# One variance and one power for the double norms of a decoder's first and third layer

## The diff under test

The second norm's scale is worked out from the variance of x alone: 1/sqrt(var + e1) for u, and 1/sqrt(var (1 + e2) + e1 e2) for v, since the variance of u is var / (var + e1) and its mean is 0. GpSimd writes both sums side by side and raises both (128x2) to the power of -0.5 in one instruction. VectorE no longer takes the variance of u. It writes v from x with the mean of x and the second root, in the same place as before, behind the first maxima. The semaphores of the second variance and the second root are gone.

```diff
@@ -751,14 +751,17 @@
                                                      bass.IndirectOffsetOnAxis(ap=slot_u[:, k, t:t + 1], axis=0)
                                                      ).then_inc(got(t)[0], 16)
 
-            def inverse_root(tile, which, p):
-
-                var_, eps = ("var1", 1e-5) if which == 0 else ("var2", 1e-6 if tile.l == ATT1 else 1e-5)
-                wait_apart(pool, (var_, reached(var_, tile)))
-                nc.gpsimd.tensor_scalar(eps_sum[:, p], mv[:, p, 1:2], eps, None, ALU.add).then_inc(S["pool_r"], 1)
-                wait(pool, "pool_r", tile, which + 1)
-                nc.gpsimd.tensor_tensor(rstd[:, p, which:which + 1], eps_sum[:, p], half_neg[:, 0:1],
-                                        ALU.pow).then_inc(S["rstd1" if which == 0 else "rstd2"], 1)
+            def inverse_root(tile, p):
+
+                first, second = 1e-5, 1e-6 if tile.l == ATT1 else 1e-5
+                n = increments("pool_r", tile.l)
+                wait_apart(pool, ("var1", reached("var1", tile)))
+                nc.gpsimd.tensor_scalar(eps_sum[:, p, 0:1], mv[:, p, 1:2], first, None, ALU.add).then_inc(S["pool_r"], 1)
+                if n == 2:
+                    nc.gpsimd.tensor_scalar(eps_sum[:, p, 1:2], mv[:, p, 1:2], 1.0 + second, first * second, ALU.mult,
+                                            ALU.add).then_inc(S["pool_r"], 1)
+                wait(pool, "pool_r", tile)
+                nc.gpsimd.tensor_tensor(rstd[:, p, 0:n], eps_sum[:, p, 0:n], half_neg[:, 0:n], ALU.pow).then_inc(S["rstd1"], 1)
 
             def rotation(l):
                 return const[:, C_ROT:C_DECAY].rearrange("p (l s m k) -> p l s m k", l=2, s=2, m=2 * KC)[:, ROTARY.index(l)]
...
@@ -818,9 +821,9 @@
                 f, p = NEXT[tile.l], tile.p
                 wait_apart(pool, ("n_var", n_reached("n_var", f, tile.t)))
                 per, eps = (1.0 / D, 1e-6) if f == MOE0 else (1.0, 1e-5)
-                nc.gpsimd.tensor_scalar(eps_sum[:, p], mv[:, p, 1:2], per, eps, ALU.mult, ALU.add).then_inc(S["pool_n"], 1)
+                nc.gpsimd.tensor_scalar(eps_sum[:, p, 0:1], mv[:, p, 1:2], per, eps, ALU.mult, ALU.add).then_inc(S["pool_n"], 1)
                 pool.wait_ge(S["pool_n"], n_reached("pool_n", f, tile.t))
-                nc.gpsimd.tensor_tensor(rstd[:, p, 0:1], eps_sum[:, p], half_neg[:, 0:1], ALU.pow).then_inc(S["n_rstd"], 1)
+                nc.gpsimd.tensor_tensor(rstd[:, p, 0:1], eps_sum[:, p, 0:1], half_neg[:, 0:1], ALU.pow).then_inc(S["n_rstd"], 1)
 
             def norm_base(tile):
 
...
@@ -862,13 +865,10 @@
 
             def step(at):
                 if 3 in at and not first_crossed(at[3]) and not (at[3].l == RET and isinstance(at[3].t, int) and at[3].t == 2):
-                    inverse_root(at[3], 0, at[3].p)
+                    inverse_root(at[3], at[3].p)
                     if at[3].l == RET and isinstance(at[3].t, int) and at[3].t == 1:
-                        inverse_root(tiles_of(RET, 2), 0, 0)
+                        inverse_root(tiles_of(RET, 2), 0)
                 norm_root(normed(at))
-                if 3 in at:
-                    if at[3].l in TWO_NORMS:
-                        inverse_root(at[3], 1, at[3].p)
                 if 2 in at:
                     rotate(at[2])
                     padding(at[2])
...
@@ -1759,23 +1759,10 @@
                         wait(dve, "base_sb", two)
                 ts(u[:, p], x_tile(tile.t), mv[:, p, 0:1], rstd[:, p, 0:1], ALU.subtract, ALU.mult).then_inc(S["u_norm"], 1)
 
-            def second_variance(tile):
-                p = tile.p
-                wait(dve, "u_norm", tile)
-                if tile.l == ATT0:
-                    moments(u[:, p], p, "var2", "dve_ln", reached("dve_ln", tile, 2))
-                elif tile.l == ATT1:
-                    nc.vector.tensor_tensor_reduce(v[:, p], u[:, p], u[:, p], 1.0 / D, 0.0, ALU.mult, ALU.add,
-                                                   mv[:, p, 1:2]).then_inc(S["var2"], 1)
-
             def second_norm(tile):
                 p = tile.p
                 if tile.l in TWO_NORMS:
-                    wait(dve, "rstd2", tile)
-                    if tile.l == ATT0:
-                        ts(v[:, p], u[:, p], mv[:, p, 0:1], rstd[:, p, 1:2], ALU.subtract, ALU.mult).then_inc(S["v_norm"], 1)
-                    else:
-                        ts(v[:, p], u[:, p], rstd[:, p, 1:2], None, ALU.mult).then_inc(S["v_norm"], 1)
+                    ts(v[:, p], x_tile(tile.t), mv[:, p, 0:1], rstd[:, p, 1:2], ALU.subtract, ALU.mult).then_inc(S["v_norm"], 1)
 
             def decay(tile, half):
 
...
@@ -2015,8 +2002,6 @@
                     attended(out)
                 if first:
                     normalise(first[0])
-                    if first[0].l in TWO_NORMS:
-                        second_variance(first[0])
                     if first[0].l == RET and first[0].t == 0:
                         combine_next(at)
                 for tile in first[1:]:
```

More of the change, by code:

```diff
@@ L158 @@
 SOFTMAX = (ATT0, XATT0, ATT1, XATT1)
-SOME = {"var2": TWO_NORMS, "rstd2": TWO_NORMS, "v_norm": TWO_NORMS, "base_sb": SOFTMAX, "swapped": ROTARY,
+SOME = {"v_norm": TWO_NORMS, "base_sb": SOFTMAX, "swapped": ROTARY,
         "zmax_sb": (ATT0,), "zero_exp": (ATT0,), "pad_mask": (XATT0,), "pad_in": (XATT0,), "gn_var": (RET,),
@@ L163 @@
 PER_TILE = {"s_out": (2, 2, 2, 0, 2), "s_max": (2, 2, 2, 0, 2), "st_out": (2,) * 5, "probs": (2,) * 5, "pv_out": (2,) * 5,
-            "dve_ln": (2, 1, 1, 1, 1), "dve_nm": (4, 1, 1, 0, 1),
+            "dve_ln": (1, 1, 1, 1, 1), "dve_nm": (4, 1, 1, 0, 1),
             "dve_o": (2, 1, 1, 1, 1), "pool_r": (2, 1, 2, 1, 1), "pool_m": (0, 2, 0, 2, 0)}
@@ L213, in build @@
         rstd = sb("rstd", [P, 2, 2])
-        eps_sum = sb("eps_sum", [P, 2, 1])
+        eps_sum = sb("eps_sum", [P, 2, 2])
         v = sb("v", [P, 2, D])
@@ L367, in sem @@
             return S[name]
-        for name in ("var1 rstd1 u_norm var2 rstd2 v_norm base_sb uT_out hT_sb qk_out v_out qk_sb swapped rotated o_sb centred qe_sb va_sb "
+        for name in ("var1 rstd1 u_norm v_norm base_sb uT_out hT_sb qk_out v_out qk_sb swapped rotated o_sb centred qe_sb va_sb "
                      "s_out s_max st_out probs pv_out nm_sb m_out inj_sb zero_exp o_norm oT_out oT_sb y_out x_done "
@@ L898, in _ @@
             pool.wait_ge(S["late_in"], 80)
-            inverse_root(tiles_of(XATT0, 0), 0, 0)
+            inverse_root(tiles_of(XATT0, 0), 0)
             pool.wait_ge(S["acc_done"], units("acc_done", MLP, F_EXPERTS[MLP] - 1, GROUPS - 1, GT))
```

## What the kernel has to compute

```python
def _layernorm(x, axis=-1, eps=1e-05):
    m = jnp.mean(x, axis=axis, keepdims=True)
    v = jnp.var(x, axis=axis, keepdims=True)
    return (x - m) / jnp.sqrt(v + eps)
...
x = x + _L0_attn_ref(_layernorm(x, axis=-1), L0_attn_ln1_g, L0_attn_ln1_b, ...)   # first layer, norms again:
        return (x - m) * jax.lax.rsqrt(v + EPS) * g + b                            # EPS = 1e-05
...
x = x + _L0_ffn_ref(_layernorm(x, axis=-1), L0_ffn_norm1_w, ...)                   # third layer, norms again:
        return x * jax.lax.rsqrt(jnp.mean(x * x, axis=-1, keepdims=True) + EPS) * w   # EPS = 1e-06
```

## Where the time went without the edit

| | |
|---|---|
| time, median of 3 (lowest to highest) | 1413.63 us (1412.63 to 1415.0) |
| the profiled execution: its time, its span | 1429.93 us, 1428.1 us |
| mean granted clock of TensorE | 0.961 of full speed |
| busy over the span: PE, DVE, ACT, POOL | 89%, 60%, 40%, 45% |
| ATT0, 60 to 90 us: busy PE, DVE, ACT, POOL | 27.99, 25.42, 16.89, 17.33 of 30 us |
| ATT1, 480 to 510 us: busy PE, DVE, ACT, POOL | 28.74, 24.87, 17.23, 15.45 of 30 us |
| chain that ended last, by engine | PE 55%, DVE 22%, issue 9%, POOL 5%, DMA 5% |

### Profiler output for the unedited kernel

How to read it: one execution, slowest core, us unless ns; L and a number is a source line. 1 busy time by engine, 2 the same in 40 slices (tenths; PEclk the granted TensorE clock), 3 DMA queues, 4 the chain that set the end, 5 groups by cost and what they waited for, 6 DMA issues and landing times.

```text
span 1428.1 us, 35852 instructions
## 1 busy us (share of the span) xinstructions
PE 1273.5 (89%) x13189; PEld 1066.0 (75%) x13189; DVE 853.7 (60%) x2071; ACT 570.3 (40%) x1272; POOL 638.7 (45%) x885
## 2 busy tenths in 40 slices
PE   5999879989999999989999999689989999549895
PEld 4777658977777788768989999667767887448674
DVE  4888833348888788757311121379866788744335
ACT  2555545424444555633222222135444555314220
POOL 4455531036664455620233333268764444355253
PEclk9999989989999999999999999899999999869997
DMA  6000000020000000001699999510000000069933
GB/s 258 3 2 0 2 31 1 1 93 17 16 12 2 9 17 11 20 9 45 228 327 317 344 333 325 186 54 27 8 13 20 24 30 17 18 199 356 278 101 111
DMA packets 47376, 137.88 MB, mean 97 GB/s; under 512 B 6925, under 2 KB 29646, under 8 KB 41104
## 3 DMA queue, kind: packets, MB, share of 16 engines
q1 hardware_dynamic: 32944, 110.37, 22.0%
q0 software_dynamic: 7536, 19.67, 4.4%
q10 hardware_dynamic: 6768, 6.16, 1.3%
HBM read 119.54 MB, written 17.56 MB: 96 GB/s over the span
## 4 chain that ended last, share of the span: by engine, by line
PE 55%; DVE 22%; issue 9%; POOL 5%; DMA 5%; ACT 2%; DVEq 0%; SPq 0%; POOLq 0%; ACTq 0%
PE ps L1118 10%; PE ps L1352 10%; PE ps L1036 7%; DVE negmax L1794 6%; PE ps L1364 5%; PE ps L1080 4%; PE ps L1060 3%; PE ps L981 3%; DMA row_in<-rows_of,from_u 3%; PE ps L984 2%; PE ps L922 2%; PE ps L1087 2%; DVE u L1760 2%; PE ps L969 1%; POOL gn L887 1%
## 5 line engine op out<-in xcount | busy, mean ns | idle before, releaser
L1418 ACT ACTIVATE probsT_all<-ps 128x1024 f32<-128x1024 f32 x128 | 131.1, 1024 | 165.1 <-PE ps L984 165.1
L1794 DVE TENSOR_REDUCE negmax<-ps 128x8 f32<-128x1024 f32 x128 | 156.0, 1218 | 45.7 <-PE ps L981 45.3
L1352 PE MATMUL ps<-hT,w_tile 128*128 128x128 f32 x1304 | 164.6, 281 | 10.7 <-issue 5.3
L1352 PEld LDWEIGHTS ps<-hT,w_tile 128*128 128x128 f32 x1304 | 156.6, 197 | 14.0 <-issue 13.2
L984 PE MATMUL ps<-qe,kf 32*128 32x256 f32 x1280 | 151.4, 384 | 0.0
L981 PE MATMUL ps<-kf,qe 32*128 32x128 f32 x2048 | 146.8, 282 | 0.0
L981 PEld LDWEIGHTS ps<-kf,qe 32*128 32x128 f32 x2048 | 128.2, 188 | 1.6 <-issue 0.8
L758 POOL TENSOR_SCALAR eps_sum<-mv 128x1 f32<-128x1 f32 x112 | 25.4, 227 | 220.5 <-DVE mv L1731 131.0
L984 PEld LDWEIGHTS ps<-qe,kf 32*128 32x128 f32 x1280 | 109.5, 187 | 3.9 <-issue 2.7
L2356 DVE TENSOR_TENSOR h_in<-ps,act_sb 128x512 f32<-128x512 f32 x39 | 27.0, 692 | 140.0 <-PE ps L1352 126.5
L1411 ACT ACTIVATE hT<-ps,vecs 128x128 f32<-128x128 f32 x142 | 47.1, 385 | 143.7 <-PE ps L1337 118.6
(11 more groups left out here) (287 smaller groups left out, 3232.0 us busy)
## 6 DMA issues: line engine op xcount, KB each, us to landing
w_tile<-in_w_f SPq DMA_DIRECT2D x29, 1536.0 KB
w_tile<-in_w_f SPq DMA_DIRECT2D x47, 385.0 KB
y_back<-in_w_f SPq DMA_DIRECT2D x10, 1536.0 KB
back_of<-w_odd ACTq DMA_DIRECT2D x47, 128.0 KB
ctxT<-in_ctxT SPq DMA_DIRECT2D x32, 128.0 KB, 2.0
rows_of<-nv SPq DMA_DIRECT2D x32, 128.0 KB, 1.7
w_even<-in_w_att SPq DMA_DIRECT2D x3, 1024.0 KB, 7.0
y_back<-back_of SPq DMA_DIRECT2D x6, 512.0 KB, 5.4
```

The lines of the kernel that those rows point to most:

```text
L1352: last = mm(ps[:, 2 * which + at.two, fc * P:(fc + 1) * P], w[:, col:col + P], rowT[:, at.two, c, :], start=c == 0, stop=c == KC - 1)
L1418: nc.scalar.activation(half_of(probsT_all, half), ps[:, 2:4].rearrange("p b n -> p (b n)"), ACT.Exp, scale=HD ** -0.5).then_inc(S["probs"], 1)
L1794: nc.vector.tensor_reduce(m, ps[:, 0:2].rearrange("p b (h k) -> p (b h) k", h=HB), AX.X, ALU.max, negate=True).then_inc(S["s_max"], 1)
```

## On the chip

New time over old: 0.9971, so close to no change.

The changed kernel takes 1411.81 us (median of 13, 1408.55 to 1415.3) against 1415.25 us for the kernel before (median of 13, 1412.63 to 1417.94). The ratio is 0.9971, with a 95% interval of 0.9958 to 0.9983: faster by 0.29%, about 4.1 us (2.4 to 5.9). The plain distance of the two medians is 3.4 us and lies in that interval.

What follows compares the result with a forecast made beforehand. VectorE (up to the first maxima) and TensorE were taken to share the limit. Terms of -1.4 (first tile), -1.6 (first layer) and +1.6 us (third layer) summed to -1.4 us, giving 1412.2 us; range 1405.5 to 1418.

Steps and rivals of the forecast that it cites:

- Where the limit lies: First and third layer: VectorE until the first maxima, then TensorE (93%, 96% busy); at most 0.7 us a first-layer tile winnable.
- The collision: GpSimd's qe, no longer behind the second root, runs under u and nv; nv takes 1.13 us, as in the fifth layer.
- The start: First tile of the first layer: one longer root and no second trip to GpSimd give about 1.4 us back.
- First layer, 0.1 us a tile: First layer: nv ends about 0.1 us sooner on each of 16 tiles, -1.6 us.
- Third layer, 0.1 us a tile lost: Third layer: nv ends about 0.1 us later a tile, since the 1.14 us stretch needs about 1.4 in the fifth layer's order.
- the feared slower case: Third layer: qe holds u, then the copy into r_all holds nv, 0.4 us on 16 tiles, 1419 us; slower overall 0.25.
- the term of +1.6 us: Third layer: the whole layer's loss from nv ending about 0.1 us later a tile.
- The sum: Whole kernel: -1.4 for the first tile, -1.6 for the first layer, +1.6 for the third, together -1.4 us.
- no change that counts: Whole kernel: time within 0.2% of the kernel before, chance 0.38; faster by over 0.2% had 0.37.

## Review

### Why the prediction was right, and where it was not

**Main cause.** The change took 0.61 us of statistics a tile from VectorE in the first layer and 0.43 us in the third, and a second trip to GpSimd in both, and yet gave only about 4.1 us of 1415 (ratio 0.9971, 0.9958 to 0.9983). The reason is that the second trip had also kept GpSimd's expansion of the queries (qe, 1.04 us) behind the norms of VectorE. Without it qe runs beside u and nv, and one of them lasts until qe is done. With one wait that holds qe back until nv is written, u and nv took their 0.34 to 0.41 us again and the same kernel took 1399.22 us, 11.6 us less than the changed kernel run beside it (1410.84). Its profile places 8.7 of them in the tiles of the two layers (3.4 in the first and 5.3 in the third). The same profile lost 5.3 us while the first layer filled, with slow matmuls, and won 3.4 us between the first and the second layer with less time at the lower clock; so where the rest of the timed 11.6 us lies is not shown.

**Where the limit lies: right.** The forecast said that VectorE up to the first maxima is on the path in both layers, and that TensorE, 93% and 96% busy, leaves at most 0.7 and about 0.4 us a tile. With qe held back a tile became 0.41 us shorter than before in the first layer (10.70 to 10.29) and 0.43 us in the third (9.37 to 8.94), where TensorE was then busy 85.87 of 86 us.

**The collision: right, and read from another layer of the kernel before.** In the fifth layer of the kernel before, nv took 1.13 us instead of 0.40, with qe starting 0.08 us ahead of it. The forecast carried that order into the first layer. There nv took 1.12 us and ended 0.14 us behind qe; in three of its steps qe started 0.05 to 0.11 us ahead of u, and u took 1.08 to 1.15 us and nv, where there was one, 0.40. Both ways the first maxima of the steps with nv started 1.37 to 1.39 us behind u. The Trainium skill, page "SBUF — State Buffer", section "Who interferes with whom", says that a tensor_scalar of VectorE in its two-port mode and GpSimd contend for a shared pair of ports, that whoever issues first holds it for the whole instruction and the other fully blocks. The traces agree: the norm that starts second ends 0.14 to 0.16 us behind qe. The same section says that tensor_reduce never contends on this chip, and the first maxima beside GpSimd's work kept their 1.21 to 1.23 us, also with qe itself beside them when it was held back.

**The start: right.** The forecast gave 1.4 us for the first tile, where v had to wait for statistics and a root of its own. v started at 10.01 instead of 11.54 us, 1.53 us sooner. The longer root had its price there as well: u, which waits for it, started 0.45 us later.

**First layer, 0.1 us a tile: right.** The distance between tiles fell from 10.70 to 10.61 us. The gain of the start and of the tiles did not quite add up: the last u of the layer came 1.5 us sooner in two profiles of the changed kernel, and 2.5 us sooner when only the first layer was changed. The two with 1.5 us had 3.4 us at the lower clock level (1.2 GHz) at 25.7 us of the span, the other had none. With the first layer changed alone the kernel took 1411.86 us, ratio 0.9974 (0.9954 to 0.9995), so by the timed runs the measured gain belongs to this layer and its start within the error. The changed kernel's own profiles do not show it so plainly: of the 1.5 us only 0.2 us were left at the start of the second layer, behind 3.4 us more at the lower clock level.

**Third layer, 0.1 us a tile lost: size near, instruction wrong.** The forecast expected nv to be held. Instead qe started 0.15 to 0.34 us ahead of u, and u was held, 0.85 to 1.03 us. That was the first half of the feared slower case, in which the copy of u into the residual base would then hold nv too. The second half did not come: nv took 0.34 us, since it started before the copy; u ended at 514.14, nv ran from 514.06 to 514.40, and the copy started at 514.39. In the steps without nv the copy started 0.17 us behind the end of u, so most of those 0.25 us is not nv's doing. A tile took 9.44 instead of 9.37 us. Over the whole layer the term of +1.6 us was too big: the distance from the second u to the last grew by 0.7 us (129.62 to 130.30), and the first tile gave 0.5 us back (9.61 to 9.14), since v needs no second variance there. Changed alone, this layer gave a ratio of 1.0011 (0.999 to 1.0031).

**The sum: too small.** The forecast gained 1.4 us of 1413.63 and called it no change that counts; the measured gain is 4.1 us (2.4 to 5.9). That the forecast time of 1412.2 us lies so near the measured 1411.81 is partly luck: the kernel before took 1415.25 us in the longer series, not 1413.63, and by the medians the gain was forecast 2.0 us too small, from a start that was 1.6 us too low. The term that was mis-sized is the third layer's, +1.6 forecast and about +0.2 us at its last u. The step that was missing is that the sum stopped with the layers, where the granted clock moved too: the changed kernel lost 1.3 us between the first and the second layer and won 2.2 us behind the third. Behind the third layer, from its last nv to the first step of the routing, the changed kernel's two profiles took 47.9 us against 50.1, and TensorE's granted clock was 1.00 from 606 to 620 us, and 0.76 before. Every profile with the third layer changed (four) lacks that stretch of 6.8 us at the lower level, and the two with the old third layer have it. How busy TensorE was from 484 to 570 us does not tell them apart (82.40 us of 86 with the stretch; 81.67 and, with qe held back, 85.87 without), and the timed runs with only that layer changed leave less than 1.4 us for a gain. So whether the 2.2 us are part of the timed gain stays open, and so does what triggers the stretch.

### What to carry to other kernels

When a change removes an engine's trip to another engine, ask what that trip had kept back there: the next instruction of the other engine moves forward and may land beside the very instructions that were to become faster. A place in the same trace where that order already exists (here the fifth layer, nv 1.13 instead of 0.40 us) gives the price before anything is built. Put such a bulk operation where the partner engine reads PSUM or waits, with one more wait on a semaphore that exists: here it turned a gain of 4 us into one of 16 (1415.34 to 1399.22 us).

### What the runs showed of the hardware

- A tensor_scalar of VectorE, 128x256 f32 in SBUF, takes 0.34 to 0.41 us alone and up to 1.15 us beside a GpSimd tensor_tensor of 128x512 f32 (1.04 us); it then ends 0.14 to 0.16 us behind it. The held instruction shows as a long one in VectorE's records. The GpSimd instruction that starts while u runs is itself a little longer, 1.06 to 1.13 us in the first layer of the changed kernel.
- GpSimd's power of 128x2 takes 724 ns and of 128x1 mostly 550 to 600 ns, so the second root in one instruction costs about 0.12 to 0.17 us.
- At the start of the execution TensorE's speed does not always show in the granted clock: with the column at 1.00, sixteen score matmuls took 2.08 us in one profile and 1.16 us in the others.
- With identical code, the profiled executions agreed within 0.2 us up to 665 us and differed by 8.5 us at 920 us, behind the first mixture of experts, whose rows and weights come by DMA.
